# State-space stage: GpSimd's bias addition waits for the load of the row tile instead of for the normalised rows

## The edit

One wait of GpSimd is replaced. The addition `hb = h + out_bias` of a tile waited for the semaphore that VectorE raises after it has normalised the same tile; it now waits for the semaphore of that tile's load. The order of GpSimd's instructions is the same, and so is all that is computed.

```diff
             def head(s, d):
                 pool.wait_ge(var_ready, s.t(d + 1))
                 pool.tensor_tensor(rstd[:, s.slot(d, 2), :], ve[:, s.slot(d, 2), :], mhalf[:, :], ALU.pow).then_inc(rstd_ready, 1)
                 if s.live(d - 6):
                     pool.wait_ge(result_ready, s.t(d - 5))
-                pool.wait_ge(xn_ready, s.t(d + 1))
+                pool.wait_ge(h_loaded[s.slot(d, 3)], 16 * (s.lap(d, 3) + 1))
                 pool.tensor_tensor(hb[:, s.slot(d, 6), :], h[:, s.slot(d, 3), :], orow[:, :], ALU.add).then_inc(hb_ready, 1)
```

## The program it belongs to

```python
x = layernorm(h)
B, C = x @ B_w.T + B_b, x @ C_w.T + C_b
dt = softplus(x @ dt_w.T + dt_b)
dA = dt * -exp(A_log)                       # cumulative sums within chunks of 64 rows
Y_diag = einsum(C, B, exp(segsum(dA)), x * dt)
states = recurrence over chunks of einsum(B, decay, x * dt)
Y_off = einsum(C, prev_states, exp(cumsum(dA)))
h = h + (Y_diag + Y_off + D * x) @ out_w.T + out_b
```

## The kernel as it stood

| | before |
|---|---|
| time, median of 3 runs | 3809.85 us (3796.16 to 3826.21) |
| profiled execution, its own time | 3805.23 us |
| profiled execution, span of the trace | 3803.5 us |
| TensorE busy | 3127.5 us (82%) |
| VectorE busy | 2086.4 us (55%) |
| ScalarE busy | 1410.9 us (37%) |
| GpSimd busy | 1370.3 us (36%) |
| mean granted TensorE clock | 0.881 |

### One profiled run, no edit

One profiled execution on the slowest core, in us unless ns is written; L12 is line 12 of the kernel. 1 busy time (PEld: TensorE's weight loads), 2 busy tenths in 40 slices (PEclk: granted clock), 3 DMA queues, 4 the chain that ended last, 5 costly groups with the idle time before them and its releaser, 6 DMA issues. The chain is left out here.

```text
span 3803.5 us, 67882 instructions
## 1 busy us (share of the span) xinstructions
PE 3127.5 (82%) x23303; PEld 1869.6 (49%) x23304; DVE 2086.4 (55%) x4189; ACT 1410.9 (37%) x2567; POOL 1370.3 (36%) x1502
## 2 busy tenths in 40 slices
PE   4548888887887885999999599999999557379899
PEld 1535444444454552444444266666666457334444
DVE  8944444344434445999998366656664665612222
ACT  5543333233323332777777433333332531011111
POOL 0013434333333332666666111111111011766565
PEclk6868999889988897999999799999999555689999
DMA  8750000000000002111110211111110456245455
GB/s 287 212 177 21 23 21 23 21 23 23 21 20 23 20 15 107 40 41 41 39 42 32 90 37 49 51 51 51 51 34 26 134 166 228 104 150 197 165 194 173
DMA packets 152678, 306.46 MB, mean 81 GB/s; under 512 B 27899, under 2 KB 47996, under 8 KB 150336
## 3 DMA queue, kind: packets, MB, share of 16 engines
q1 hardware_dynamic: 109544, 178.32, 14.2%
q0 software_dynamic: 25664, 82.99, 6.6%
q10 hardware_dynamic: 17248, 41.95, 3.3%
HBM read 185.61 MB, written 121.24 MB: 81 GB/s over the span
## 5 line engine op out<-in xcount | busy, mean ns | idle before, releaser
L2698 PE MATMUL exp_ps<-expert_weights,exp_xT 128*128 x880 | 399.2, 597 | 1.6 <-ACT exp_xT L2650 1.6
L1148 POOL TENSOR_TENSOR ffn_val<-ffn_val,ffn_gate 128x512 f32<-128x512 f32 x192 | 244.0, 1271 | 195.0 <-DVE ffn_val L1263 169.3
L639 POOL TENSOR_TENSOR ssd_dA_steps<-ssd_dA,ssd_causal 128x2048 f32<-128x2048 f32 x48 | 187.7, 3910 | 340.7 <-DVE ssd_dA L766 340.7
L936 PEld LDWEIGHTS ssd_ps<-ssd_x_dt,ssd_mixing_matrix 64*64 64x64 f32 x6144 | 210.1, 139 | 168.3 <-issue 168.3
L1854 PE MATMUL att_ps<-att_x_parts,att_qkv_ternary 128*128 128x384 bf16 x1536 | 276.2, 331 | 2.8 <-DVE att_x_parts L1715 2.5
L2672 DVE SCALAR_TENSOR_TENSOR exp_result<-exp_ps,gates_of_places,exp_row_pair 128x512 f32<-128x512 f32 x110 | 82.6, 751 | 348.7 <-PE exp_ps L2698 348.7
L927 PE MATMUL ssd_ps<-ssd_out_wT,ssd_YT 128*128 128x512 f32 x384 | 253.2, 749 | 0.9 <-ACT ssd_YT L718 0.7
L2650 ACT ACTIVATE exp_xT<-exp_ps 128x512 f32<-128x512 f32 x110 | 65.7, 597 | 481.6 <-PE exp_ps L2688 481.6
L2698 PEld LDWEIGHTS exp_ps<-expert_weights,exp_xT 128*128 128x128 f32 x880 | 159.6, 191 | 161.3 <-issue 161.3
L936 PE MATMUL ssd_ps<-ssd_x_dt,ssd_mixing_matrix 64*64 64x16 f32 x6144 | 238.0, 211 | 0.0
L899 PE MATMUL ssd_ps<-ssd_dA_steps,ssd_strictly_later 128*128 128x512 f32 x384 | 205.8, 684 | 17.3 <-issue 17.0
(11 more groups left out here) (384 smaller groups left out, 6669.5 us busy)
## 6 DMA issues: line engine op xcount, KB each, us to landing
ssd_h<-h SPq DMA_DIRECT2D x48, 256.0 KB, 2.6
h<-ssd_result SPq DMA_DIRECT2D x48, 256.0 KB, 2.0
ffn_h<-h SPq DMA_DIRECT2D x48, 256.0 KB, 2.6
h<-ffn_result SPq DMA_DIRECT2D x48, 256.0 KB, 2.0
att_h<-h SPq DMA_DIRECT2D x16, 768.0 KB, 6.1
att_h_again<-h SPq DMA_DIRECT2D x16, 768.0 KB, 4.9
first_rows<-att_result SPq DMA_DIRECT2D x48, 256.0 KB, 2.0
rt_h<-first_rows SPq DMA_DIRECT2D x48, 256.0 KB, 3.7
```

What stands on the lines that cost most here:

```text
L639: pool.tensor_tensor(R[:, :, :], dA[:, p, :].unsqueeze(2).broadcast_to([P, HEADS, CH]), spread(u01[:, :], 1, HEADS), ALU.mult).then_inc(R_ ...
L936: last = pe.matmul(PY[r, HD * hh:HD * hh + HD], M[r, hh, :], xdt[r, p, HD * hh:HD * hh + HD], start=True, stop=True)
L1148: tt(vp[:, s.slot(0, 2), c], vp[:, s.slot(0, 2), c], gp[:, c], ALU.mult).then_inc(product_ready, 1)
L2698: last = pe.matmul(Y[s.slot()][:, :], xT[:, s.slot(0, 2), k, :], wall[:, k, bass.ds(e, 1), :].rearrange("p a n -> p (a n)"), start=(k == 0 ...
```

## On the chip

Change in run time: -5.9%.

The changed kernel takes 3586.34 us (median of 4 runs, 3576.78 to 3587.82) against 3810.61 us before. The ratio is 0.9405, with a 95% interval of 0.9365 to 0.9446: faster by 224 us. The profiled execution spans 3583.8 us.

A forecast was written before the change was run, and what follows sets the result against it. TensorE was taken to set the pace in the state-space stage, with one stall per tile. A gain of 2.5 us of wait and 1.4 us of clock in 46 tiles, near 180 us, gave 3630 us, between 3590 and 3700 us.

The forecast's parts named there:

- where the stall is: State-space stage: TensorE idles 3.93 us before the state product, until GpSimd makes its operand behind the addition; 180.9 us in 46 waits.
- what the removed wait is worth: GpSimd's addition before the operand: operand up to 2.87 us earlier, counted as 2.5 us; TensorE then waits about 1.4 us.
- the charge: 0.4 us taken off the 2.87 us, as GpSimd's addition and VectorE's masked multiplications may slow each other.
- the strongest way to no gain: Addition and multiplications, sharing memory access, slow each other by the whole 2.87 us and the clock still falls: 3810 us.
- the clock: TensorE behind its wait: full clock would save 0.95 and about 0.7 us; 1.4 us a tile expected back.
- The discount: For TensorE's clock, most but not all of 0.95 and about 0.7 us was expected back: 1.4 us a tile.
- the sum: Whole state-space stage: 3.9 us a tile from earlier operand and clock, in 46 tiles, near 180 us.

## Review

### Why the prediction was right or wrong

**The cause.** In the kernel before, GpSimd's bias addition stood ahead of the operand of the state product (inputs times decay) and waited for VectorE's normalised rows, which it doesn't read. TensorE therefore stood idle for some 3.9 us in 46 of the 48 tiles, and within 2 us of the end of 44 of these waits its granted clock fell from 1.00 to 0.50 (1.2 GHz instead of 2.4 GHz). The change removed most of the one and all of the other in undisturbed tiles: the idle time is 1.40 us, the clock is at 1.00 behind it, and such a tile went from 23.79 us to 19.57 us. The two shares were measured apart. With the operand as late as before, but four products of constants in TensorE's idle time, the kernel took 3708.2 us, where the kernel before took 3813.7 us beside it: 106 us come from the clock alone, and the remaining 122 us down to 3586.3 us from the earlier operand. With the operand made ahead of the addition, and the addition's wait left in place, the kernel took 3536.7 us, less than with the change. With the change, but the operand made late again by two spare additions of GpSimd, it took 3746.3 us. So what counts is when the operand is made, not when the addition is.

**Right: where the stall is, and what the removed wait is worth.** The forecast put TensorE's stall down to the addition's wait ahead of the operand. It took 2.87 us off the operand's time, charged 0.4 us for GpSimd and VectorE slowing each other, and left TensorE a wait of about 1.4 us. The trace after has 1.40 us. From the start of the addition to the end of the operand's instruction it was 2.70 us before (616.90 to 619.60 us) and from the end of the power it is 3.04 us after (589.33 to 592.37 us): the charge is 0.34 us.

**Right: the engines get in each other's way, without harm.** All 192 masked multiplications took 133.3 us before and 202.4 us after, the normalisation 0.54 us before and a mean of 1.07 us after. The Trainium skill, page "GPSIMD Engine Reference", section "Specifications", says that GpSimd's interfaces to SBUF are shared with VectorE and contend with VectorE's instructions with two SBUF inputs or in a two-port mode. The masked multiplications, whose two inputs lie in SBUF, agree with it by these numbers; which mode the normalisation ran in is shown by no run. TensorE waited for the multiplications only 8.0 us in the whole stage, so the strongest way to no gain that was named, a loss of the whole 2.87 us to this, did not come about.

**Wrong in size: the clock.** The forecast read 0.95 us and about 0.7 us a tile from the clock's rows, and then took only 1.4 us of these 1.65 us. With the idle time filled by products of constants, and the operand still as late, an undisturbed tile was 1.76 us shorter (22.03 us). The kernel before shows the same by itself: in two of its tiles the clock stayed up behind a wait of 3.93 us, and each of them took 22.10 us, 1.69 us less than the others. The first lines are of such a tile, the last of one in which the clock fell (a row of its timeline, and windows of both with the granted clock third from the end; TensorE has 48 instructions in the one and 24 in the other):

```profile
597.64 1.12 PE L916 MATMUL ssd_ps<-ssd_x_dt_decay,ssd_B_C_rows 128*128 128x512 f32 x2 [3.93 <-POOL ssd_x_dt_decay L654]
...
597.60:603.00 5.40, 5.36 (x48) 3.47 (x48) 0.69 (x1) 1.68 (x4) 0.92 (x1) 1.00 0.16 49
...
619.70:625.10 5.40, 5.36 (x24) 3.10 (x25) 0.69 (x1) 0.18 (x2) 0.92 (x1) 0.69 0.20 52
```

The discount had no row behind it; in undisturbed tiles after the change the clock stays up throughout. The 4.22 us of such a tile are 2.53 us of idle time and 1.69 us of clock. The Trainium skill, page "TensorE: Matmul & The Clock Gate", section "HAM oscillation", describes a loop in which a recurring wait for a DMA lets TensorE's clock fall anew in every round. The kernel before does the same with a wait for GpSimd, by its 0.50 behind 44 of 46 waits.

**Wrong: the sum counted only undisturbed tiles.** The forecast was 46 tiles at 3.9 us, near 180 us. 45 tiles at the 4.22 us of an undisturbed one gave 190 us, and 32 us came on top from places that the sum put at nothing. 12 us lie at the start of the stage. The first tile's state product waited 4.29 us before and not at all after, which makes 4.6 us; then TensorE worked nearly without a break in both kernels, but before at a clock of 0.50 for most of the tile, and after at 1.00. 20 us lie in odd tiles, most of them in three tiles of 31.4 us before, in which the clock stayed at 0.50 long after the wait, with TensorE busy all the time. Windows of the first tile before and after, of one of the three, and of the products behind a restart after (the granted clock is the third number from the end):

```profile
285.00:295.00 10.00, 10.00 (x131) 8.05 (x130) 3.60 (x7) 4.06 (x11) 5.13 (x2) 0.50 0.01 2
...
280.00:290.00 10.00, 9.52 (x117) 6.07 (x115) 8.47 (x14) 5.88 (x15) 7.27 (x4) 1.00 0.02 5
...
753.00:769.00 16.00, 16.00 (x102) 8.98 (x101) 5.61 (x11) 2.54 (x5) 5.49 (x3) 0.50 0.04 16
...
506.40:512.00 5.60, 5.58 (x7) 2.39 (x8) 1.39 (x2) 1.19 (x2) 2.71 (x3) 0.50 0.01 3
```

What sets off these long stretches is not shown. They also occur without the wait (one of 20.5 us after the change), and the trace of the changed kernel with the operand made late has the wait and none of them, so part of the 20 us may be luck of the execution that was traced.

At the loop's five restarts TensorE issues late by up to 3.5 us. Before, that delay went on through VectorE's normalisation to the addition, which waited up to 9.5 us there, and the usual wait for the operand was added to it. After, GpSimd runs on during the delay, and the state product of such a tile begins without a wait. Yet a tile at a restart and the next took 53.9 us together before and 44.6 us after (means of five), only 0.8 us more than the gain of two undisturbed tiles, 4 us in all: TensorE still stops at the restart, and the clock still falls to 0.50 behind it. How the 32 us divide was read from one trace of each kernel and not timed apart.

### What to carry to other kernels

On an engine that works strictly in order, ask of each wait not only whether its own instruction needs it, but who stands behind it: here an addition with no haste held up an operand that the busiest engine was idle for, and moving the operand ahead of the addition was worth more (277 us) than loosening the addition's wait (224 us). Read the odd tiles too (the first, those at a restart, those in which the clock stays low), with their own rows: here they held 32 us of the 222 us, which a sum over undisturbed tiles leaves out. Where TensorE idles at the same place in every round, read the granted clock of the stretch behind it, and not the duration of the next product alone: in some tiles of the kernel before the state product took 1.12 us as at full clock, and the clock fell just behind it. The clock's share was nearly as large as that of the wait (106 us and 122 us), and can be measured by filling the idle time with products of constants.

### What the runs showed of the hardware that was not expected

A float32 product of 128x512 shows as two instructions, and fillers in a row took 0.89 us each (twelve in 5.32 us), where six had been expected in 3.2 us. The kernel before with four useless products added to each of its 48 tiles is 106 us faster, since they keep TensorE's clock up: no state product of that run has the clock at 0.50 behind its wait. In the kernel before the clock could also stay at 0.50 for 16 us and more while TensorE was busy without a break (753 to 769 us).
